# Mixture of experts: every expert on every token, against blocks of 128 tokens of one expert each

**Trace summary.** One profiled execution on the slowest core, in us unless ns is written; L12 is line 12 of the kernel. 1 busy time (PEld: TensorE's weight loads), 2 busy tenths in 40 slices (PEclk: granted clock), 3 DMA queues, 4 the chain that ended last, 5 costly groups with the idle time before them and its releaser, 6 DMA issues. The chain is left out here.

```text
span 923.1 us, 20571 instructions
## 1 busy us (share of the span) xinstructions
PE 849.0 (92%) x7558; PEld 693.8 (75%) x7558; DVE 551.8 (60%) x1507; ACT 397.4 (43%) x886; POOL 254.0 (28%) x581
## 2 busy tenths in 40 slices
PE   5477899999999999999999999986979999999998
PEld 3356678777787777787777877774868888888887
DVE  0836556657657657566576577557674455545554
ACT  2132355545555555555455555444413233323332
POOL 1200055263281461552632811124101011011000
PEclk9587599999999999999999999997989999999999
DMA  8000000000000000000000000020020020020002
GB/s 254 8 0 1 1 2 1 2 1 2 2 2 2 1 2 2 2 1 2 2 2 2 1 2 2 2 83 1 1 69 1 1 69 1 0 68 0 0 0 91
DMA packets 16326, 15.87 MB, mean 17 GB/s; under 512 B 5488, under 2 KB 12912, under 8 KB 16240
## 3 DMA queue, kind: packets, MB, share of 16 engines
q1 hardware_dynamic: 16240, 14.69, 5.1%
HBM read 12.59 MB, written 2.10 MB: 16 GB/s over the span
## 5 line engine op out<-in xcount | busy, mean ns | idle before, releaser
L726 ACT ACTIVATE prob<-sc 128x512 f32<-128x512 f32 (+3 forms) x384 | 175.9, 490 | 138.8 <-PE sc L594 126.4
L803 DVE CUSTOM_DVE_ANT_0 mxp<-mxp,mask_qk 128x512 f32<-128x512 f32 (+3 forms) x256 | 121.3, 514 | 54.7 <-PE mxp L573 54.4
L569 PE MATMUL mxp<-khi,qhi 48*128 48x512 f32 (+3 forms) x384 | 146.8, 382 | 3.1 <-DVE qlo L791 1.5
L590 PE MATMUL sc<-qhi,khi 50*128 50x512 f32 (+3 forms) x384 | 145.2, 378 | 1.9 <-DVE qhi L834 1.7
L759 POOL TENSOR_SCALAR_AFFINE_SELECT prob<-prob 128x128 f32<-128x128 f32 x256 | 70.3, 292 | 267.8 <-ACT prob L726 265.7
L573 PE MATMUL mxp<-khi,qlo 48*128 48x512 f32 (+3 forms) x384 | 134.2, 350 | 0.0
L571 PE MATMUL mxp<-klo,qhi 48*128 48x512 f32 (+3 forms) x384 | 134.2, 349 | 0.0
L592 PE MATMUL sc<-qlo,khi 48*128 48x512 f32 (+3 forms) x384 | 132.8, 346 | 0.0
L594 PE MATMUL sc<-qhi,klo 48*128 48x512 f32 (+3 forms) x384 | 132.4, 345 | 0.0
L1219 DVE TENSOR_TENSOR hm<-sg,pc 128x512 f32<-128x512 f32 x64 | 43.8, 688 | 117.4 <-ACT sg L1141 117.4
L1141 ACT ACTIVATE sg<-pc 128x512 f32<-128x512 f32 x64 | 38.1, 598 | 167.1 <-PE pc L70 167.1
(11 more groups left out here) (194 smaller groups left out, 1843.1 us busy)
## 6 DMA issues: line engine op xcount, KB each, us to landing
gu<-in_guT SPq DMA_DIRECT2D x8, 512.0 KB, 5.0
xT<-in_xT SPq DMA_DIRECT2D x4, 512.0 KB, 7.2
xin<-in_x SPq DMA_DIRECT2D x4, 512.0 KB, 10.0
dn<-in_dnT SPq DMA_DIRECT2D x8, 256.0 KB, 5.1
out_h<-h SPq DMA_DIRECT2D x4, 512.0 KB, 2.9
wkr<-in_W_krope SPq DMA_DIRECT2D x1, 512.0 KB, 5.2
wqx<-in_W_qrope SPq DMA_DIRECT2D x1, 256.0 KB, 5.5
wo<-in_W_o SPq DMA_DIRECT2D x1, 256.0 KB, 3.7
```

The source lines that it names most:

```text
L569: pe.matmul(out, qhi[own, r, q], khi[own, r, keys], start=True, stop=False)
L590: pe.matmul(out, khi[more, r, key], qhi[more, r, q], start=True, stop=False)
L726: act.activation(prob[:, u, lo:W], sc[u % BANKS][:, lo:W], ACT.Exp, scale=SCALE).then_inc(exp_done, 1)
L803: dve.tensor_tensor_reduce(out=chunk, in0=chunk, in1=mask_qk[:, W - w:W], scale=1.0, scalar=LOWEST, op0=ALU.add, op1=ALU.max, accum_out=ro ...
```

**Timings so far.**

| what | value |
|---|---|
| median of 3 runs | 923.49 us |
| profiled execution, its own time and its span | 924.84 us, 923.1 us |
| TensorE busy, and its granted clock over the span | 849.0 us, 0.956 |
| VectorE, ScalarE, GpSimd busy | 551.8, 397.4, 254.0 us |
| from 712 to 905 us: TensorE busy, clock | 193.00 of 193.00 us, 1.00 |
| the same stretch: VectorE, ScalarE, GpSimd busy | 97.58, 61.76, 18.23 us |
| SiLU of 128x512 (L1141), product of 128x512 (L1219) | 598 ns, 688 ns |
| scaling and adding 128x256 (L1229) in the stage | 476 ns |
| store of the output, issue to landing | 2.9 us |

**Computes.**

```python
x = layernorm(h).reshape(-1, 256)
probs = softmax(x @ gate_weight.T)
top_w, top_i = top_k(probs, K)
top_w = top_w / clip(sum(top_w, -1), 1e-12)
primary_mask = zeros(E, bool).at[top_i[:, :1]].set(True)
sim = where(primary_mask[None, :], similarity_matrix, -inf)
expert_map = where(~primary_mask & (max(sim, -1) >= 0.7), argmax(sim, -1), arange(E))
dense = zeros((N, E)).at[rows, expert_map[top_i]].add(top_w)
...
gu = einsum('nh,efh->enf', x, gate_up_proj)          # E x N x 512
g, u = split(gu, 2, axis=-1)
y = einsum('enf,ehf->enh', silu(g) * u, down_proj)   # E x N x 256
h = h + einsum('ne,enh->nh', combine, y)
```

**Modification.** Each token is worked only by the experts it chose. For each of the two choices VectorE and TensorE work out, for each expert, how many tokens chose it and each token's rank among them, and so a place in a list of 23 blocks of 128 places, in which every block belongs to one expert. A one-hot matmul turns places into lists of token numbers and weights. The normalised rows and `h` are written to memory side by side; GpSimd gathers the 128 rows of a block by index. Per block TensorE turns the rows, multiplies them (now the stationary operand) with the expert's weights, whose number it reads into a register, turns the hidden rows, and multiplies again. First choices' results are written to memory in place order. For second choices, VectorE adds `h`, the block's own result and the first choice's result, which is gathered by index, and GpSimd scatters the rows to the output. All eight experts' weights stay on the chip.

```diff
+K_BLOCKS = TT + E - 1
+N_BLOCKS = 2 * K_BLOCKS
+Y_RING, W_RING, C_RING, R_RING = 6, 3, 5, 4
...
@@ scalar engine: rows to memory, and its part of a step
+                def take_tokens(n):
+                    act.wait_ge(xn_ready, 4 * n + 4)
...
+                    act.dma_start(to[:, tiles, 0:D], xn[:, tiles, :]).then_inc(rows_in, 16)
+                    act.dma_start(to[:, tiles, D:2 * D], h[:, tiles, :]).then_inc(rows_in, 16)
...
+                def weighted(i):
+                    act.wait_ge(dn_ps, i + 1)
...
+                    act.activation(cb[:, i % C_RING, :], ps[6 + i % 2][:, 0:D], ACT.Copy,
+                                   scale=share[:, i:i + 1]).then_inc(res_ready, 1)
...
+                for i in range(N_BLOCKS + 2):
+                    if i < N_BLOCKS:
+                        silu(i)
+                    if i + 2 < N_BLOCKS:
+                        high_tokens(i + 2)
+                    if 1 <= i <= N_BLOCKS:
+                        high_hidden(i - 1)
+                    if 2 <= i < K_BLOCKS + 2:
+                        weighted(i - 2)
@@ GpSimd: the indexed transfers
+                def rows_of(i):
+                    if i == 0:
+                        pool.wait_ge(rows_in, 16 * 2 * NW)
+                        pool.wait_ge(idx_ready, 1)
+                    elif i == K_BLOCKS:
+                        pool.wait_ge(idx_ready, 2)
+                    j = i - Y_RING
+                    if j >= K_BLOCKS:
+                        pool.wait_ge(fin_ready, j - K_BLOCKS + 1)
+                    elif j >= 0:
+                        pool.wait_ge(blk_turned, j + 1)
+                    pool.indirect_dma_start(yb[:, i % Y_RING, :], None, rows_y[:, :],
+                                            bass.IndirectOffsetOnAxis(ap=gidx[:, i:i + 1], axis=0)).then_inc(y_in[i % Y_RING], 16)
+                def first_results(b):
...
+                    if b >= R_RING:
+                        pool.wait_ge(sum_ready, b - R_RING + 1)
+                    pool.indirect_dma_start(rb[:, b % R_RING, :], None, rows_r[:, :],
+                                            bass.IndirectOffsetOnAxis(ap=pidx[:, b:b + 1], axis=0)).then_inc(r_in[b % R_RING], 16)
+                def results(b):
+                    pool.wait_ge(sum_ready, b + 1)
+                    pool.indirect_dma_start(d["out"], bass.IndirectOffsetOnAxis(ap=sidx[:, b:b + 1], axis=0),
+                                            cb[:, b % C_RING, :], None, bounds_check=B * T - 1,
+                                            oob_is_err=False).then_inc(out_done[b % C_RING], 16)
+                for i in range(Y_RING):
+                    rows_of(i)
+                for i in range(N_BLOCKS):
+                    if i + Y_RING < N_BLOCKS:
+                        rows_of(i + Y_RING)
+                    if 0 <= i + 1 - K_BLOCKS < K_BLOCKS:
+                        first_results(i + 1 - K_BLOCKS)
+                    if 0 <= i - 2 - K_BLOCKS:
+                        results(i - 2 - K_BLOCKS)
@@ tensor engine
+                def ranks(c):
...
+                    pe.matmul(out, before, f[:], start=True, stop=False)
+                    for s in range(1, TT):
+                        pe.matmul(out[:, s:TT, :], ones, f[:, 0:TT - s, :], start=False, stop=(s == TT - 1))
...
+                def table(c, out):
...
+                    for t in range(TT):
+                        last = pe.matmul(out[:, 0:n], place_hot[c][:, t, :], tab[:, t].rearrange("p c b -> p (c b)")[:, 0:n],
+                                         start=(t == 0), stop=(t == TT - 1))
...
+                def turn_block(i):
+                    pe.wait_ge(y_in[i % Y_RING], used(i, Y_RING))
+                    if i >= 2:
+                        pe.wait_ge(yl_ready, i - 1)
+                    for c in range(DC):
+                        last = pe.transpose(ps[2 + i % 2][:, c * P:(c + 1) * P], yb[:, i % Y_RING, c * P:(c + 1) * P], ident[:])
+                    last.then_inc(blk_turned, 1)
+                def owner_of(i):
+                    if i % K_BLOCKS == 0:
+                        pe.wait_ge(eid_ready, i // K_BLOCKS + 1)
+                    return pe.value_load(eid[0:1, i:i + 1], min_val=0, max_val=E - 1)
+                def up(i, e):
+                    pe.wait_ge(yl_ready, i + 1)
+                    if i >= 2:
+                        pe.wait_ge(hm_ready, i - 1)
+                    for c in range(DC):
+                        chunk = slice(c * P, (c + 1) * P)
+                        last = three(pe, ps[i % 2][:], (yh[:, i % 3, chunk], yl[:, i % 3, chunk]),
+                                     (guh[:, bass.ds(e, 1), c, :], gul[:, bass.ds(e, 1), c, :]), c == 0, c == DC - 1)
+                    last.then_inc(up_ps, 1)
...
+                logits()
+                turn_logits()
+                ranks(0)
+                ranks(1)
+                table(0, ps[7])
+                turn_block(0)
+                turn_block(1)
+                pe.wait_ge(w_lo, E)
+                for i in range(N_BLOCKS + 2):
+                    if i < N_BLOCKS:
+                        owners[i] = owner_of(i)
+                        up(i, owners[i])
+                    if i + 2 < N_BLOCKS:
+                        turn_block(i + 2)
+                    if 1 <= i <= N_BLOCKS:
+                        turn_hidden(i - 1)
+                    if i >= 2:
...
+                        down(i - 2, owners[i - 2])
+                    if i == 5:
+                        pe.wait_ge(res_ready, 3)
+                        table(1, ps[6][:, D:2 * D])
@@ vector engine, after the routing
+                for i in range(N_BLOCKS + 5):
+                    if i < N_BLOCKS:
+                        gated(i)
+                    if i + 2 < N_BLOCKS:
+                        low_tokens(i + 2)
+                    if 1 <= i <= N_BLOCKS:
+                        low_hidden(i - 1)
+                    if K_BLOCKS + 2 <= i < N_BLOCKS + 2:
+                        finish(i - 2)
+                    if K_BLOCKS + 5 <= i:
+                        total(i - 5)
+                    if i == 0:
+                        place(1)
+                    elif i == 1:
+                        place_rows(1, 0)
+                    elif i == 2:
+                        place_rows(1, 1)
+                    elif i == 3:
+                        block_columns(1)
...
```

More of the change, by code:

```diff
@@ L941, in experts @@
-        ex_in = [sem(f"ex_in{u}") for u in range(2)]
+        gu = sb("gu", [P, W_RING, DC, 2 * F])
+        dn = sb("dn", [P, W_RING, FC, D])
+        guh = sb("guh", [P, E, DC, 2 * F], F32R)
+        gul = sb("gul", [P, E, DC, 2 * F], F32R)
+        dnh = sb("dnh", [P, E, FC, D], F32R)
+        dnl = sb("dnl", [P, E, FC, D], F32R)
+        yb = sb("yb", [P, Y_RING, 2 * D])
+        yh = sb("yh", [P, 3, D], F32R)
+        yl = sb("yl", [P, 3, D], F32R)
+        hmh = sb("hmh", [P, 2, F], F32R)
@@ new lines, in experts @@
+        hml = sb("hml", [P, 2, F], F32R)
+        sg, hm = att[:, 0:2, :], att[:, 2:4, :]
+        cb, rb = att[:, 4:4 + C_RING, :], att[:, 4 + C_RING:4 + C_RING + R_RING, :]
+        place_hot = [attT[:, c, :].rearrange("p (t s) -> p t s", s=P) for c in range(2)]
+        tab = sb("tab", [P, TT, 4, K_BLOCKS])
+        R = {n: sb("r_" + n, [P, TT, E]) for n in ("lg", "ex", "p", "eq", "cd", "f1", "f2", "p2")}
+        S = {n: sb("s_" + n, [P, TT]) for n in ("mx", "sum", "r", "m1", "m2", "c", "w1", "w2", "t", "q",
+                                                "pos0", "pos1", "blk0", "blk1", "in0", "in1")}
@@ new lines, in experts @@
+        owner, later = (lgs[:, i * K_BLOCKS * E:(i + 1) * K_BLOCKS * E].rearrange("p (b e) -> p b e", e=E) for i in range(2))
+        eid = sb("eid", [P, N_BLOCKS], mybir.dt.int32)
+        gidx = sb("gidx", [P, N_BLOCKS], mybir.dt.uint32)
+        pidx = sb("pidx", [P, K_BLOCKS], mybir.dt.uint32)
+        sidx = sb("sidx", [P, K_BLOCKS], mybir.dt.uint32)
+        ones, before, places = (k["mask_qk"][:, i * P:(i + 1) * P] for i in range(3))
+        iot = sb("iot", [P, E])
+        steps128 = sb("steps128", [P, TT])
@@ new lines, in experts, with quarter @@
+        blocks = sb("blocks", [P, K_BLOCKS])
+        token = sb("token", [P, TT])
+        nowhere = sb("nowhere", [P, 2])
+        F12, WT = (R["f1"], R["f2"]), (S["w1"], S["w2"])
+        rows_y = nc.dram_tensor("rows_y", (B * T, 2 * D), F32, kind="Internal").ap()
+        rows_r = nc.dram_tensor("rows_r", (K_BLOCKS * P, D), F32, kind="Internal").ap()
+        ps = [ctx.enter_context(nc.psum_tensor(f"pc{i}", [P, W], F32)) for i in range(8)]
+        def quarter(i):
+            return ps[4 + i // 2][:, (i % 2) * D:(i % 2 + 1) * D]
@@ L943, in experts, with used, first_of @@
+        ex_in = [sem(f"ex_in{u}") for u in range(W_RING)]
+        y_in = [sem(f"y_in{u}") for u in range(Y_RING)]
+        r_in = [sem(f"r_in{u}") for u in range(R_RING)]
+        res_out = [sem(f"res_out{u}") for u in range(C_RING)]
```

(200 more changed lines are left out.)

318 lines of the change are left out of this document (160 added, 158 removed).

**Outcome.** Run time went down by 6.4%.

The kernel takes 865.45 us (median of four runs, 861.73 to 867.77) against 924.49 us for the kernel before in the same comparison: ratio 0.9359, 95% interval 0.932 to 0.9399. The profiled execution is the fastest of the four, 861.73 us with a span of 860.0 us. Some 5 us of its lead lie ahead of the change: the first matmul of the output projection comes at 603.3 us, against 608.1 us in the trace of the kernel before, in code that is the same. TensorE's granted clock was 0.68 and 0.93 of full speed from 25 to 50 and 50 to 75 us, against 0.57 and 0.80.

A forecast was written before the change was run, and what follows sets the result against it. TensorE was taken as the limit before the change; after it, TensorE would wait on GpSimd's indexed transfers in the second half. 672 + 23 x 2.7 + 6 + 23 x 4.9 + 7 = 860 us, range 815 to 910.

The forecast's parts named there:

- first block's matmuls begin at: Start of the first block's matmuls, after logits, routing and first gather: estimated at 672 us instead of 627.
- 23 blocks of first choices, with the interruption: First half, TensorE the limit: 23 x 2.7 us, plus 6 us while placing second choices interrupts VectorE.
- 23 blocks of second choices: Second half, where TensorE waits for GpSimd's in-order indexed transfers: 23 x 4.9 us.
- last scatter to the end: End of the kernel: 7 us for the last scatter.
- The routing: Before the first block: logits end near 645 us, some 40 VectorE steps at 0.32 us, matmul groups, comparisons, first gather.
- the interruption by the second choices' placement: In the first steps, placing second choices interrupts VectorE, about 6 us.
- the mechanism: Second half: a later block's gather stands behind the scatter waiting for a sum, 0.5 + 2.9 + 2.9 - 1.4 = 4.9 us a block.
- The other side: Second half: three transfers a block one after the other at 2.9 us each, 200 us, about 947 us; slower 0.06.

**Why the prediction was right, term by term.**

**What was forecast.** 860 us, in a range of 815 to 910, from five terms. The measured median is 865.45 us, and the profiled execution's span is 860.0 us. That the numbers lie so close is luck: the errors of the terms cancel (+7, +3, -22 and +12 us).

| term | forecast, us | in the profiled execution, us |
|---|---|---|
| first block's matmuls begin at | 672 | 679.25 |
| 23 blocks of first choices, with the interruption | 62 + 6 = 68 | 70.9 (to 750.16) |
| 23 blocks of second choices | 113 | 91.2 (to 841.4) |
| last scatter to the end | 7 | 18.6 |

This execution had come to the output projection 4.8 us earlier than the kernel before, in unchanged code. In the three runs that change only the second half (scatters later, a plain transfer for an indexed one, both) the first block's matmuls begin at 684.4 to 684.7 us. On that footing the first error is +12 and the sum is 5 us too small, which is where the median lies.

**The main cause.** The kernel became faster because TensorE has far less to multiply: a step of 512 tokens through one expert took 8.3 us and there were 32, 265 us; a block of the first half takes 2.79 us and there are 46, 128 us if TensorE set the pace of all. In matmuls of the same two sizes it is 32 x 48 = 1,536 before and 46 x 12 = 552 after. With every projection matmul of the blocks done twice, which puts back 552 of the 984 taken away, the kernel took 924.27 us instead of 865.45. So the time follows the number of TensorE's matmuls, most of all in the first half, and taking them away is what made the kernel faster. That this is just the time of the kernel before (ratio 0.9995) is chance: with only part of the work put back, the rest is what the change costs elsewhere.

**Where the rest of the gain went.** 137 us fewer of TensorE's work (265 - 128) gave 59 us. In the kernel before the first expert matmul starts here:

```profile
626.82 0.47 PE L68 MATMUL pc<-yh,guh 128*128 128x512 f32 x1
```

From it to the end of the span the time shrank from 296.3 us (626.8 to 923.1) to 180.8 us (679.25 to 860.0), 115.5 us less, but that matmul starts 52.4 us later (which leaves 63.1 us between these two spans, 4.8 of them ahead of the change). Of the delay 37.1 us are the routing (642.1 to 679.25), which used to run under the first expert's matmuls and now stands ahead of all of them; most of the rest is the normalising and the logits of the later tokens, which had run beside these matmuls too. Within the stretch, TensorE is idle for 18 of 87.4 us of the second half and for 18.6 us at the end.

**The routing was the first term that was too small.** It was sized at 27 us from the end of the logits (645 to 672), from VectorE steps at 0.32 us, two groups of small matmuls and a gather. Measured from the end of the logits it is 39.0 us (640.25 to 679.25). Two causes show. Steps of 0.29 us took 0.92 to 2.44 us while GpSimd subtracted weights, 7.8 us more in six steps. And three groups of small matmuls stand ahead of the first block, two of ranks (the 30 main matmuls of each 6.41 us) and one table (7.10 us), all at a granted clock of 0.50. The second choice's table, with more columns, took 3.71 us at a granted clock of 1.00. From 664.86 us on, table, first gather and turning stand one behind the other. Yet the stretched steps were not the only chain ahead of the table: with the last three subtractions moved behind the routing the steps were back at 0.29 us and the kernel took 866.12 us, because VectorE then waited 4.47 us for the rank matmuls and because the moved subtractions stretched the next chain. What a routing without either would take was not tried.

**The first half was right.** TensorE is the limit there, busy 49.29 of 50 us, at 2.79 us a block against 2.7 forecast, and the interruption by the second choices' placement came as forecast: 70.9 us in all against 68.

**In the second half the mechanism was right and its size was not.** The gather of a later block stands behind the scatter of the newest sum in GpSimd's order. So the forecast had a chain of a sum, two issues on GpSimd and a landing, 0.5 + 2.9 + 2.9 us, span one step and 1.4 us of TensorE's work, and came to 4.9 us a block. In a loop of the trace it is 5.9 us from the start of the sum to the transposes that wait for the gather (799.50 to 805.42), not 6.3: the sum 0.42 us, 0.83 us to the issue of the scatter, 1.32 us to that of the gather, 3.35 us until TensorE turns its rows. An issue takes 1.28 us, not 1.45, and the landing of a gather, 3.6 us (median), counts from the start of its issue, so the two overlap where the forecast added them. Beside one step this time holds 2.0 us, not 1.4 (the next up-projection begins at 803.44). So a block takes 3.9 us in this loop, 3.85 on average over the half, and the term was 22 us too large. That the wait binds first, and the number of issues next, is shown by three runs. With the scatter issued two steps later the kernel took 858.57 us instead of 865.45: nine of the 23 scatters had waited for a sum, 12.2 us in all, and now none did beyond the usual gap of 0.3 us. With one of the three indexed transfers replaced by a plain one it took 863.56 us, no change that can be told. With both it took 847.76 us: the issues, 3.84 us a block, are the limit close behind the wait.

The DMA page of the Trainium skill ("DMA: Bandwidth & Descriptors", section "Anatomy of one DMA — SWDGE (gpsimd) path") gives a transfer issued from GpSimd about 2.0 us plus its bytes over 436 GB/s, an estimate of 2.6 us for the 256 KB of a gather. The trace does not agree: 3.2 to 4.6 us from issue to landing, median 3.6.

**The tail was too small in the forecast.** After the last matmul GpSimd still has scatters and gathers to issue, one each 1.28 us, until 850.8 us; then no engine is busy for 9.2 us to the end of the span. The kernel before ends 3.3 us after its last store is issued (919.8 to 923.1). What fills the last microseconds no run here takes apart. They were 9.1 to 9.2 us in the four programs with 92 indexed transfers, and 7.3 and 7.4 us in the two with 69.

**The other side.** It was forecast at 947 us, slower than before, if the three indexed transfers of a second-half block ran one after the other at 2.9 us each. They do not: issues follow each other after 1.28 us while earlier transfers are still on their way.

**What to carry to other kernels.**

When work is made sparse by gathering, three prices stand against the matmuls saved: the routing in front of the first block, the issue of each indexed transfer on one engine, and the place of a scatter in that engine's order. Look in an in-order queue for an issue that waits for the newest result and stands ahead of a load of later work; moving it back two steps was worth 7 us here, and cutting the number of issues was worth nothing that could be told until that was done. Where two limits lie close (3.97 and 3.84 us a block), take away each and both before one is called the cause.

**What the runs showed of the hardware.**

- An indexed transfer of 128 rows mostly holds GpSimd for 0.95 to 1.02 us (the longest in the kernel after 1.19), and the next can begin 0.30 us later, whether the rows have 2 KB (the gather of tokens) or 1 KB (results and scatter). Medians from issue to landing: 3.6, 3.1 and 2.5 us.
- VectorE's steps of 128x128 with two operands in SBUF, 0.29 us elsewhere, took 2.02 to 2.44 us beside a subtraction of 128x1024 on GpSimd and 0.92 us beside one of 128x512; reductions in the same stretch stayed at 0.29 us. Each of the six stretched steps ended 0.14 to 0.16 us after the subtraction that it ran beside, so it lasted as long as what was left of that. With the subtractions moved, a step of 128x8 with a single operand took 2.24 us beside one as well. The Trainium skill ("Advanced Engine Details and Errata", section "GPSIMD Details") says that GpSimd shares a read and a write interface with VectorE and conflicts with its instructions that have two inputs in SBUF or use a two-port mode. The trace agrees for the steps with two operands.
- The granted clock of TensorE was 0.50, the lower of its two levels, from 642.1 to 679.25 us. It was busy 23.16 of these 37.15 us, and not in short pieces: with rank matmuls from 649.18 to 663.86 us and with the table from 664.86 to 671.96. In the first half's steady part, busy 49.29 of 50 us, it was 1.00. A group of 32 table matmuls took 7.10 us at 0.50 and 3.71 us at 1.00.
- A second-half block that follows a wait can also run at the lower clock: TensorE waited 2.49 us for a gather, until 797.54 us, and from 799.50 to 802.20 us the granted clock was 0.50 and an up-projection's matmuls followed each other after 0.43 us instead of 0.23 (up-projections of the first half).
